# A recommender kernel on one core: history ids picked by a one-hot product on VectorE, user rows gathered first

## The chip, the cores and the metric

One Trainium2 chip, of which the kernel uses one core. The metric is the device time of that core in microseconds (us), the median of several executions. Times inside an execution come from one profiled execution. Engines are called PE (TensorE; PEld is its weight load), DVE (VectorE), ACT (ScalarE), POOL (GpSimd) and SP (SyncE), as the profile calls them; a q behind the name is the engine's own queue, from which DMAs are issued.

## What is computed

The reference scores 2048 samples of a recommender. Each sample has a user, an item, a category, a duration bucket, 25 + 3 dense features and a history of 200 ids. The history rows (64 wide) are scored against the item by a small network, weighted by a softmax and summed; the sum and all other features go through a three-layer network.

```python
u_emb = user_W[user_id]; i_emb = item_W[item_id]; c_emb = cat_W[item_category]; d_emb = dur_W[item_dur_bkt]
hist = hist_W[history_seq]                                  # 2048 x 200 x 64
tb = jnp.broadcast_to(i_emb[:, None, :], hist.shape)
h = relu(concat([hist, tb, hist * tb, hist - tb]) @ aW0 + ab0)
h = relu(h @ aW1 + ab1)
scores = where(history_seq == 0, -1e9, (h @ aW2 + ab2)[..., 0])
pooled = einsum('bl,bld->bd', softmax(scores), hist)
x = concat([u_emb, i_emb, c_emb, d_emb, user_dense, item_dense, pooled])
return sigmoid(relu(relu(x @ mW0 + mb0) @ mW1 + mb1) @ mW2 + mb2)
```

The history table has 62500 rows while ids are drawn up to 500000; an id past the table reads its last row. Most ids of a history are therefore that one row, and a sample has only some dozens of different rows to fetch.

## The kernel before

**Tiling.** Partition p of 128 holds the 16 samples 16p to 16p+15 (`hist_nat`: 16 histories of 200 ids on each partition). Each partition ranks its own 16 samples by how many ids are not the last row (L835 to L844); rank r of all partitions together is group r, so that the 128 samples of a group have histories of similar length. There are G = 16 groups, from long to short. `is_at[p, r, g]` is 1 where sample g of partition p has rank r.

**Fetching by rank.** The kernel gathers rows with indirect DMAs issued from POOL, one row per partition in each. By rank it gathers the histories (`hist_ids`, 16 gathers), the item rows and the user rows (`x_all`, 16 gathers each). Their row numbers are computed on VectorE: `hist_row` (L849), and `row_ids` by a product of `is_at` with the ids and a reduction (L862 to L871). POOL's order is: five memsets, 4 history gathers, 16 item gathers, 12 history gathers, 16 user gathers, then the main loop.

**Main loop.** A chunk is 8 history rows of each of the 128 samples of a group; a group has as many chunks as its longest history needs, and there are 112 chunks in all. For a chunk POOL issues up to 8 gathers of history rows into `hist_in` (four buffers), 844 altogether, all from line L352. It waits for the chunk's ids (`idx`, brought by SyncE from `rows_all`) and for ScalarE to have copied the buffer's rows out (`copied`). SyncE waits for each chunk's gathers, tells ScalarE (`landed`, L334) and loads the ids of the chunk four further on, once VectorE has sorted them. ScalarE copies the rows (L534, L540), TensorE transposes and multiplies them, VectorE multiplies by the item (`times_item`, L1031), takes the scores into an online softmax (`softmax`), and adds the weighted rows to the group's running sum (`sum_before`: the product `prod` at L1040 and its reduction at L1045).

**Once per group** VectorE does more, most of it in the group's second chunk: `pick_dense` (L1070, L1074) picks the 28 dense features of the rank from `dense_nat` by a product with `is_at` and a reduction; `prepare` (from L903) turns the next group's history ids into sort keys; and `sort_step` (from L926), once per chunk, takes the 8 largest keys into `rows_all` and `vals_all`. `masks` turns `vals_all` into two masks at the group's start. Setup, before the loop, sorts the first group, and runs an item network on TensorE and ScalarE that needs all item rows.

Of the kernel before, what the change touches and what calls it, by code (L numbers as in the profile page):

```python
# [21 lines left out]
I32 = mybir.dt.int32  # L22
ALU = mybir.AluOpType
ACT = mybir.ActivationFunctionType
AX = mybir.AxisListType

P = 128
# [11 lines left out]
def build(nc, a, out):  # L39
# [9 lines left out]
    NK = (G * MAXC + MAXC) * SLOTS  # L49
    NU, NI = a["user_W"].shape[0], a["item_W"].shape[0]  # L50
# [3 lines left out]
    FU, FI = a["user_dense"].shape[1], a["item_dense"].shape[1]  # L54
    M0, M1 = a["mW1"].shape

    X_USER, X_ITEM, X_UD = 0, D, 2 * D
# [17 lines left out]
    with ctx:  # L75
# [11 lines left out]
        hist_ids = sb("hist_ids", [P, G + 1, L], I32)  # L87
# [20 lines left out]
        place_i = sb("place_i", [P, G], I32)  # L108
        hist_row = sb("hist_row", [P, G], I32)
        is_at = sb("is_at", [P, G, G])  # L110
        picked = sb("picked", [P, 4, G, G])
        dense_nat = sb("dense_nat", [P, G, FU + FI])
        dense_pick = sb("dense_pick", [P, FU + FI, G])
# [22 lines left out]
        vals_all = sb("vals_all", [P, NK])  # L136
        keep_all = sb("keep_all", [P, NK])
        pen_all = sb("pen_all", [P, NK])
# [71 lines left out]

        ids_loaded = sem("ids_loaded")
# [5 lines left out]
        ranks_ready = sem("ranks_ready")  # L217
        hist0_gathered = sem("hist0_gathered")
        hist_gathered = sem("hist_gathered")
# [88 lines left out]
        N_CONST, N_WEIGHT, N_DENSE, N_TABLE, N_MLP = 4, 22, 2, 3, 12  # L308

        @block.sync  # L310
        def _(sp):
# [8 lines left out]
            sp.dma_start(dense_nat[:, :, 0:FU], grouped(a["user_dense"])).then_inc(dense_loaded, 16)  # L320
            sp.dma_start(dense_nat[:, :, FU:FU + FI], grouped(a["item_dense"])).then_inc(dense_loaded, 16)
# [28 lines left out]
        def _(pool):  # L350
# [19 lines left out]
            def history(g):  # L370
                rows(a["history"], hist_row[:, g:g + 1], hist_ids[:, g, :]
                     ).then_inc(hist_gathered if g else hist0_gathered, 16)

            for g in range(EARLY):
                history(g)
# [30 lines left out]
        def _(act):  # L406
            wt = a["aW0"]
            Wh, Wt, Wp, Wd = (wt[k * D:(k + 1) * D, :] for k in range(4))
            for k, name in enumerate(("user_id", "item_id", "item_category", "item_dur_bkt")):
                act.dma_start(raw_ids[:, k, :], a[name].rearrange("(p g) -> p g", g=G)).then_inc(ids_loaded, 16)  # L410
# [29 lines left out]
            mlp_loads += [(mw0[:, 0, :], a["mW0"][0:P, :]), (mw0[0:XB, 1, :], a["mW0"][M_UD:M_UD + XB, :])]  # L440
# [83 lines left out]
            act.wait_ge(side_gathered, 16 * G)  # L524
# [63 lines left out]

            act.activation(x_pe[:, 0:P], x_all[:, G, 0:P], ACT.Copy).then_inc(x_copied, 1)
# [3 lines left out]
            act.wait_ge(dense_step, G * 2 + 1)  # L593
# [212 lines left out]
        def _(dve):  # L806
# [20 lines left out]
            dve.memset(plan[:, :], DUMMY)  # L827
            dve.memset(last_score[:, G:G + 1], 0.0).then_inc(zeroed, 1)
            dve.wait_ge(zeroed, 1)


            for k in range(4):
# [13 lines left out]
            dve.tensor_scalar(count_i[:, :], ranked_i[:, :], G.bit_length() - 1, None, ALU.logical_shift_right)  # L846
            chain(dve.tensor_scalar(place_i[:, :], ranked_i[:, :], G - 1, None, ALU.bitwise_and))
            dve.tensor_copy(rank_count[:, :], count_i[:, :]).then_inc(counts_ready, 1)
            dve.tensor_scalar(hist_row[:, :], place_i[:, :], lanes[:, G:G + 1], None, ALU.add  # L849
                              ).then_inc(ranks_ready, 1)  # L850

            dve.wait_ge(ids_loaded, 64)
            sizes = (NU, NI, NC_, ND)
            for k in range(4):
                ins = dve.tensor_scalar(wrap_ids[:, k, :], raw_ids[:, k, :], 0.0, float(sizes[k]), ALU.is_lt, ALU.mult)
            chain(ins)
            chain(dve.tensor_tensor(wrap_ids[:, :, :], wrap_ids[:, :, :], raw_ids[:, :, :], ALU.add))
            for k in range(4):
                ins = dve.tensor_scalar(row_nat[:, k, :], wrap_ids[:, k, :], 0.0, float(sizes[k] - 1), ALU.max, ALU.min)
# [3 lines left out]
                is_at[:, :, :], ranked[:, :].rearrange("p (r o) -> p r o", o=1).broadcast_to([P, G, G]),  # L863
                rank_key[:, :].rearrange("p (o g) -> p o g", o=1).broadcast_to([P, G, G]), ALU.is_equal))
            for k in range(4):
                ins = dve.tensor_tensor(
                    picked[:, k, :, :], is_at[:, :, :],
                    row_nat[:, k, :].rearrange("p (o g) -> p o g", o=1).broadcast_to([P, G, G]), ALU.mult)
            chain(ins)
            chain(dve.tensor_reduce(rank_rows[:, :, :], picked[:, :, :, :], AX.X, ALU.add))  # L870
            dve.tensor_copy(row_ids[:, :, :], rank_rows[:, :, :]).then_inc(ids_ready, 1)  # L871
# [12 lines left out]
            dve.wait_ge(plan_ready, 1)  # L884

# [10 lines left out]
            PREP = 8  # L896
# [312 lines left out]
```

## Time and profile before

| | us |
|---|---|
| median of 2 executions | 1177.12 (1176.78 to 1177.47) |
| span of the profiled execution | 1176.6 |
| POOL busy | 873.3 |
| PE busy | 738.9 |
| VectorE busy | 634.9 |
| ScalarE busy | 398.8 |

The span runs from the first to the last instruction of the profiled execution; its own time is not listed apart, and the median of the runs is 0.5 us above the span. Busy time leaves out waits, semaphores and the issuing of DMAs, except that a gather from POOL is an instruction with a duration of its own. An engine's idle time is put down to what released it; "issue" is idle time in which the engine waited for nothing that the profile shows. The chain that ended last is followed back from the last instruction to whatever released each step.

### The profile page before, as it was taken

To read this page: it belongs to the slowest core of one execution; us is meant where nothing else is said; L and a number is where in the kernel's file an instruction comes from. 1 tells how busy PE (TensorE), PEld (TensorE's weight loads), DVE (VectorE), ACT (ScalarE), POOL (GpSimd) and SP (SyncE) were. 2 spreads that over 40 slices of the span, in tenths; PEclk is the share of its full clock that TensorE was granted. 3 is DMA by queue.
4 is the path that set the end of the run, shared out by engine and by line. 5 is a ranking of instruction groups with operands and counts; after the bars stand their busy time and mean duration, and the time that the engine had idled before them with its cause. 6 is when DMAs were issued, how large, how long until landed. Compare 5 with 4: busy or idle time off the path is not lost.

```text
span 1176.6 us, 15863 instructions
## 1 busy us (share of the span) xinstructions
PE 738.9 (63%) x2654; PEld 407.5 (35%) x2655; DVE 634.9 (54%) x1929; ACT 398.8 (34%) x838; POOL 873.3 (74%) x902
## 2 busy tenths in 40 slices
PE   1556566676665665766657567666666677757665
PEld 1243333334332332433324333333333343424343
DVE  7705446456464554645556464646465665646443
ACT  0213333333332333333333333333343333333333
POOL 7777777777777777777777777777777777777770
PEclk9758888888788788887788888888787887777787
DMA  7661141111111111121111111111111111111210
GB/s 113 56 27 27 26 27 26 26 27 25 27 26 26 26 26 26 27 26 27 26 27 26 26 26 26 26 26 27 26 26 26 27 25 27 26 26 26 27 26 5
DMA packets 55774, 33.70 MB, mean 29 GB/s; under 512 B 40035, under 2 KB 40983, under 8 KB 55767
## 3 DMA queue, kind: packets, MB, share of 16 engines
q0 software_dynamic: 28800, 30.40, 17.2%
q1 hardware_dynamic: 22048, 2.47, 1.6%
q10 hardware_dynamic: 4919, 0.76, 0.5%
q8 instruction: 2, 0.03, 0.0%
q14 instruction: 5, 0.04, 0.0%
HBM read 33.08 MB, written 0.01 MB: 28 GB/s over the span
## 4 chain that ended last, share of the span: by engine, by line
POOL 62%; issue 28%; POOLq 6%; DVE 1%; PE 1%; DMA 1%; ACT 0%; DVEq 0%; ACTq 0%; SPq 0%
POOL hist_in L352 58%; POOLq L395 5%; POOL x_all L352 2%; POOL hist_ids L352 1%; POOLq L397 1%; DMA hist_in<-in_hist_W,idx 1%; DVE scratch L835 0%; POOLq L387 0%; DVE row_count L836 0%; POOLq L391 0%; DMA hist_nat<-in_history 0%; POOLq L402 0%; PE psT L675 0%; POOLq L75 0%; POOLq L392 0%
## 5 line engine op out<-in xcount | busy, mean ns | idle before, releaser
L352 POOL DMA_INDIRECT hist_in<-in_hist_W,idx x844 | 816.9, 968 | 257.1 <-issue 255.6
L675 PE MATMUL psT<-ident,hist_pe 128*128 128x128 f32 x452 | 103.1, 369 | 297.9 <-ACT hist_pe L534 297.8
L1031 DVE TENSOR_TENSOR pT<-psT,itemT 128x512 f32<-128x512 f32 x113 | 78.1, 692 | 251.3 <-ACT hT L563 210.9
L675 PEld LDWEIGHTS psT<-ident,hist_pe 128*128 128x128 f32 x452 | 64.8, 180 | 347.9 <-ACT hist_pe L534 333.8
L746 PE MATMUL psL<-itemT,w_item 128*128 (+1 forms) x226 | 185.0, 915 | 0.0
L534 ACT ACTIVATE hist_pe<-hist_in 128x512 f32 (+1 forms) x113 | 71.0, 628 | 298.2 <-SPq L334 298.0
L752 PE MATMUL psL<-hT,w_hist 128*128 128x512 f32 x226 | 154.4, 771 | 0.0
L1045 DVE TENSOR_REDUCE rows_x<-prod 128x585 f32 x113 | 135.4, 1198 | 17.9 <-DVE prod L1040 15.5
L1040 DVE TENSOR_TENSOR prod<-rows_x,e 128x585 f32<-128x585 f32 x113 | 87.2, 772 | 90.8 <-ACT e L570 54.3
L776 PEld LDWEIGHTS psS<-w,h 128*128 128x128 f32 x448 | 101.5, 278 | 96.4 <-issue 96.4
L762 PE MATMUL psL<-h,w 128*64 128x256 f32 x448 | 73.1, 405 | 91.1 <-ACT h L553 91.1
L758 PE MATMUL psL<-pT,w_prod 128*128 128x512 f32 x224 | 120.6, 620 | 1.7 <-DVE pT L1031 1.4
L553 ACT ACTIVATE h<-psL,b 128x512 f32<-128x512 f32 x112 | 77.0, 687 | 102.0 <-PE psL L758 102.0
L570 ACT ACTIVATE e<-score,neg_max 128x9 f32<-128x9 f32 x112 | 34.0, 303 | 197.9 <-DVE neg_max L1059 195.8
L563 ACT ACTIVATE hT<-psT 128x512 f32<-128x512 f32 x112 | 66.9, 597 | 61.9 <-PE psT L675 59.8
L762 PEld LDWEIGHTS psL<-h,w 128*64 128x64 f32 x448 | 22.2, 135 | 186.2 <-ACT h L553 186.2
L776 PE MATMUL psS<-w,h 128*128 128x4 f32 x448 | 79.2, 282 | 0.0
L540 ACT ACTIVATE rows_x<-hist_in (+1 forms) x113 | 70.5, 624 | 0.8 <-DVE rows_x L1045 0.7
L1052 DVE SCALAR_TENSOR_TENSOR score<-psS,b,keep_all 128x8 f32<-128x8 f32 x112 | 25.1, 224 | 81.5 <-PE psS L776 81.5
L758 PEld LDWEIGHTS psL<-pT,w_prod 128*128 128x128 f32 x224 | 44.6, 214 | 55.7 <-issue 44.1
L746 PEld LDWEIGHTS psL<-itemT,w_item 128*128 128x128 f32 x226 | 53.3, 290 | 0.2
L560 ACT ACTIVATE h<-psL,b 128x256 f32<-128x256 f32 x112 | 51.5, 460 | 3.9 <-PE psL L762 3.7
(198 smaller groups left out, 763.7 us busy)
## 6 DMA issues: line engine op xcount, KB each, us to landing
hist_in<-in_hist_W,idx POOLq DMA_INDIRECT x844, 2.4
idx<-rows_all SPq DMA_DIRECT2D x116, 4.0 KB
hist_nat<-in_history SPq DMA_DIRECT2D x4, 400.0 KB, 4.6
hist_ids<-in_history,hist_row POOLq DMA_INDIRECT x16, 3.6
x_all<-in_item_W,row_ids POOLq DMA_INDIRECT x16, 5.3
x_all<-in_user_W,row_ids POOLq DMA_INDIRECT x16, 5.4
dense_nat<-in_user_dense SPq DMA_DIRECT2D x1, 200.0 KB, 6.2
mw<-in_mW ACTq DMA_DIRECT2D x1, 128.0 KB
```

The costliest lines, as they stand in the source:

```text
L352: return pool.indirect_dma_start(out=dst, out_offset=None, in_=table, in_offset=bass.IndirectOffsetOnAxis(ap=ids, axis=0))
L534: act.activation(hist_pe[:, :].rearrange("p (j d) -> p j d", d=D), rows_of(at), ACT.Copy).then_inc(copied, 1)
L553: act.activation(h1[:, :], psL1[:, :], ACT.Relu, bias=b0[:, :]).then_inc(h1_ready, 1)
L675: ins = pe.transpose(psT[:, q * P:(q + 1) * P], hist_pe[:, q * P:(q + 1) * P], ident[:, :])
L746: pe.matmul(psL1[:, :].rearrange("p (q n) -> p q n", q=PAIRS), w_item[:, :], item, start=True, stop=False)
L752: pe.matmul(psL1[:, :], w_hist[:, :], hT[:, :], start=False, stop=False)
L758: pe.matmul(psL1[:, :], w_prod[:, :], pT[:, :], start=False, stop=True).then_inc(l1_done, 1)
L762: ins = pe.matmul(psL2[u * 2 * H2:(u + 1) * 2 * H2, 0:2 * P], w1[:, :], h1[:, u * 2 * P:(u + 1) * 2 * P], start=True, stop=True)
L776: ins = pe.matmul(dst, h2[:, q * P:(q + 1) * P], w2[:, :].rearrange("p (u e) -> p u e", u=2), start=True, stop=True)
L1031: dve.tensor_tensor(pT[:, :].rearrange("p (q n) -> p q n", q=PAIRS), psT[:, :].rearrange("p (q n) -> p q n", q=PAIRS), item, ALU.mult).the ...
L1040: dve.tensor_tensor(prod[:, :, :], rows_x[:, bass.ds(other, 1), :, :].rearrange("p o j f -> p (o j) f"), e9[:, :].rearrange("p (j o) -> p ...
L1045: dve.tensor_reduce(rows_x[:, bass.ds(half, 1), SLOTS, :].rearrange("p o f -> p (o f)"), prod[:, :, :].rearrange("p j f -> p f j"), AX.X, ...
```

## The change

The histories are no longer gathered by rank. All 16 histories of a partition are in `hist_nat` already, so a group's ids are picked on VectorE: `hist_nat` (read with the sample as the innermost index) times the group's row of `is_at`, 3200 products on each partition, then a sum over the sample. This is now the head of `prepare`, so it runs once in the setup and once in each group but the last, in its second chunk.

The user rows are gathered in sample order, by ids that need no ranking, at the head of POOL's gathers, and lie beside the dense features in `x_nat` (64 + 28 = 92 features a sample). `pick_x` picks all 92 by the same kind of product as `pick_dense` did 28. User and item swap places in the network's input.

Three of POOL's five memsets go. `vals_all` shrinks to a buffer for two groups, cleared on VectorE; the masks are kept for one group only, at the same width. SyncE loads the first four chunks' ids before it waits for the totals rather than after. ScalarE no longer waits for the user rows at the end of the setup; VectorE does.

```diff
 # POOL
-            pool.memset(vals_all[:, :], LAST_KEY)
             pool.memset(rows_x[:, :, :, :], 1.0)
-            pool.memset(hist_in[:, :, :, :], 0.0)
-            pool.memset(rows_all[:, :], LAST)
-            pool.memset(hist_ids[:, G, :], LAST).then_inc(pool_zeroed, 1)
+            pool.memset(hist_in[:, :, :, :], 0.0).then_inc(pool_zeroed, 1)
             pool.wait_ge(pool_zeroed, 1)
-            pool.wait_ge(ranks_ready, 1)
-            EARLY = 4
...
-            for g in range(EARLY):
-                history(g)
+            pool.wait_ge(users_ready, 1)
+            for g in range(G):
+                rows(a["user_W"], user_ids[:, g:g + 1], x_nat[:, g, 0:D]).then_inc(side_gathered, 16)
             pool.wait_ge(ids_ready, 1)
             for g in range(G):
                 rows(a["item_W"], row_ids[:, 1, g:g + 1], x_all[:, g + 1, X_ITEM:X_ITEM + D]).then_inc(emb_gathered, 16)
-            for g in range(EARLY, G):
-                history(g)
-            for g in range(G):
-                rows(a["user_W"], row_ids[:, 0, g:g + 1], x_all[:, g + 1, X_USER:X_USER + D]).then_inc(side_gathered, 16)
...
 # SyncE
+            for p in range(DEPTH):
+                sp.wait_ge(sorted_, p + 1)
+                sp.dma_start(idx[p][:, :], rows_all[:, p * SLOTS:(p + 1) * SLOTS]).then_inc(idx_loaded[p], 16)
             sp.wait_ge(slots_ready, 3)
...
-            for p in range(DEPTH):
-                sp.wait_ge(sorted_, p + 1)
-                sp.dma_start(idx[p][:, :], rows_all[:, p * SLOTS:(p + 1) * SLOTS]).then_inc(idx_loaded[p], 16)
...
 # VectorE, setup
+            dve.wait_ge(user_loaded, 16)
+            chain(dve.tensor_scalar(user_wrap[:, :], raw_ids[:, 0, :], 0.0, float(NU), ALU.is_lt, ALU.mult))
+            chain(dve.tensor_tensor(user_sum[:, :], user_wrap[:, :], raw_ids[:, 0, :], ALU.add))
+            dve.tensor_scalar(user_ids[:, :], user_sum[:, :], 0.0, float(NU - 1), ALU.max, ALU.min
+                              ).then_inc(users_ready, 1)
...
 # VectorE, prepare
-                ids = hist_ids[:, bass.ds(g, 1), :].rearrange("p o l -> p (o l)")
+                ids = hist_ids[:, :]
+                dve.wait_ge(prep_step, step0)
+                dve.tensor_tensor(hist_pick[:, :, :], hist_nat[:, :, :].rearrange("p g l -> p l g"),
+                                  is_at[:, bass.ds(g, 1), :].broadcast_to([P, L, G]), ALU.mult
+                                  ).then_inc(prep_step, 1)
+                dve.wait_ge(prep_step, step0 + 1)
+                dve.tensor_reduce(ids, hist_pick[:, :, :], AX.X, ALU.add).then_inc(prep_step, 1)
...
 # VectorE, pick_dense becomes pick_x
-                dve.tensor_tensor(dense_pick[:, :, :], dense_nat[:, :, :].rearrange("p g f -> p f g"),
-                                  is_at[:, bass.ds(g, 1), :].broadcast_to([P, FU + FI, G]), ALU.mult
+                dve.tensor_tensor(x_pick[:, :, :], x_nat[:, :, :].rearrange("p g f -> p f g"),
+                                  is_at[:, bass.ds(g, 1), :].broadcast_to([P, FN, G]), ALU.mult
                                   ).then_inc(dense_step, 1)
                 dve.wait_ge(dense_step, g * 2 + 2)
-                dve.tensor_reduce(x_all[:, bass.ds(g + 1, 1), X_UD:X_POOL].rearrange("p o f -> p (o f)"),
-                                  dense_pick[:, :, :], AX.X, ALU.add).then_inc(dense_step, 1)
+                dve.tensor_reduce(x_all[:, bass.ds(g + 1, 1), X_USER:X_POOL].rearrange("p o f -> p (o f)"),
+                                  x_pick[:, :, :], AX.X, ALU.add).then_inc(dense_step, 1)
```

## Rows read from the trace of the kernel before

**Rows 1.** The page: the span, and busy time by engine (busy us, share, instructions).

```profile
span 1176.6 us, 15863 instructions
PE 738.9 (63%) x2654; PEld 407.5 (35%) x2655; DVE 634.9 (54%) x1929; ACT 398.8 (34%) x838; POOL 873.3 (74%) x902
```

**Rows 2.** The page: the chain that ended last, shares of the span by engine.

```profile
POOL 62%; issue 28%; POOLq 6%; DVE 1%; PE 1%; DMA 1%; ACT 0%; DVEq 0%; ACTq 0%; SPq 0%
```

**Rows 3.** Groups by line, POOL: xcount, busy us and mean ns, idle before by releaser.

```profile
L352 POOL DMA_INDIRECT hist_in<-in_hist_W,idx x844 | 816.9, 968 | 257.1 <-issue 255.6 <-ACT rows_x L540 1.2 <-ACT hist_pe L534 0.3
L352 POOL DMA_INDIRECT hist_ids<-in_history,hist_row x16 | 15.7, 983 | 9.6 <-DVE hist_row L849 5.0 <-issue 4.6
```

**Rows 4.** Timeline, POOL, setup and end: start us, duration us, instruction, idle before.

```profile
4.65 2.24 POOL L361 MEMSET hist_in<- 128x2048 f32 x1
...
15.82 1.09 POOL L352 DMA_INDIRECT hist_ids<-in_history,hist_row  x1 [5.00 <-DVE hist_row L849]
...
76.63 0.94 POOL L352 DMA_INDIRECT hist_in<-in_hist_W,idx  x1 [0.30 <-issue]
...
1149.38 0.95 POOL L352 DMA_INDIRECT hist_in<-in_hist_W,idx  x1 [0.30 <-issue]
```

**Rows 5.** The tile hist_in: duration ns min/median/max, first and last start.

```profile
L352 POOL DMA_INDIRECT hist_in<-in_hist_W,idx x844: 940/945/1669, 76.6 to 1149.4; - x169
```

**Rows 6.** Waits, all engines: engine and line, releaser, us in total, times, longest.

```profile
ACT hist_pe L534 <- SPq L334: 298.0, 94, 11.9
```

**Rows 7.** Timeline, POOL, at two picks of the loop.

```profile
104.56 0.94 POOL L352 DMA_INDIRECT hist_in<-in_hist_W,idx  x1 [0.30 <-issue]
...
266.27 1.67 POOL L352 DMA_INDIRECT hist_in<-in_hist_W,idx  x1 [0.30 <-issue]
```

**Rows 8.** Timeline, VectorE, at the same two picks.

```profile
103.59 1.19 DVE L1045 TENSOR_REDUCE rows_x<-prod 128x585 f32 x1
...
104.76 0.97 DVE L1070 TENSOR_TENSOR dense_pick<-dense_nat,is_at 128x448 f32<-128x448 f32 x1
...
266.22 0.95 DVE L1070 TENSOR_TENSOR dense_pick<-dense_nat,is_at 128x448 f32<-128x448 f32 x1
```

**Rows 9.** Timeline, ScalarE: first load of ids, first instruction of the loop.

```profile
0.78 0.41 ACTq L410 DMA_DIRECT2D raw_ids<-in_user_id  x1
...
87.88 0.63 ACT L534 ACTIVATE hist_pe<-hist_in 128x512 f32<-128x512 f32 x1 [11.89 <-SPq L334]
```

**Rows 10.** DMA issues by line: count, KB each, median us to landing.

```profile
raw_ids<-in_user_id ACTq DMA_DIRECT2D x1, 8.0 KB, 3.6
```

**Rows 11.** Timeline, VectorE, in the setup.

```profile
14.66 0.23 DVE L849 TENSOR_SCALAR hist_row<-place_i,lanes 128x16 int32<-128x16 int32 x1
...
28.14 0.39 DVE L903 TENSOR_SCALAR key_wrap<-hist_ids 128x200 f32<-128x200 int32 x1 [1.55 <-issue]
...
31.76 0.17 DVE L928 TENSOR_SCALAR rows_all<-top 128x8 f32 x1 [0.17 <-DVE top L926]
```

**Rows 12.** Groups by line and shape, VectorE, columns as in rows 3.

```profile
L1045 DVE TENSOR_REDUCE rows_x<-prod 128x585 f32 x113 | 135.4, 1198 | 17.9 <-DVE prod L1040 15.5
L1040 DVE TENSOR_TENSOR prod<-rows_x,e 128x585 f32<-128x585 f32 x113 | 87.2, 772 | 90.8 <-ACT e L570 54.3 <-issue 36.5
...
L1070 DVE TENSOR_TENSOR dense_pick<-dense_nat,is_at 128x448 f32<-128x448 f32 x16 | 15.4, 960 | 0.0
...
L1074 DVE TENSOR_REDUCE x_all<-dense_pick 128x448 f32 x16 | 9.9, 620 | 2.6 <-DVE dense_pick L1070 2.6
...
L916 DVE TENSOR_TENSOR key<-key_row,pen_pad 128x200 f32<-128x200 f32 x16 | 6.0, 373 | 0.5
...
L836 DVE TENSOR_REDUCE row_count<-scratch 128x4 f32<-128x800 f32 x4 | 3.9, 986 | 0.1
...
L870 DVE TENSOR_REDUCE rank_rows<-picked 128x64 f32<-128x1024 f32 x1 | 1.2, 1220 | 0.0
```

More of the change, by code:

```diff
@@ L86, in build @@
         hist_nat = sb("hist_nat", [P, G, L], I32)
-        hist_ids = sb("hist_ids", [P, G + 1, L], I32)
+        hist_pick = sb("hist_pick", [P, L, G])
+        hist_ids = sb("hist_ids", [P, L])
+        user_ids = sb("user_ids", [P, G], I32)
+        user_wrap = sb("user_wrap", [P, G])
+        user_sum = sb("user_sum", [P, G])
         raw_ids = sb("raw_ids", [P, 4, G], I32)
@@ L135, in build @@
         rows_all = sb("rows_all", [P, NK], I32)
-        vals_all = sb("vals_all", [P, NK])
-        keep_all = sb("keep_all", [P, NK])
-        pen_all = sb("pen_all", [P, NK])
+        vals_two = sb("vals_two", [P, 2 * LW])
+        keep = sb("keep", [P, LW])
+        pen = sb("pen", [P, LW])
         pen_pad = sb("pen_pad", [P, L])
@@ L845, in _ @@
             chain(dve.tensor_copy(ranked_i[:, :], ranked[:, :]))
[L846 to L847 removed]
+            chain(dve.tensor_scalar(count_i[:, :], ranked_i[:, :], G.bit_length() - 1, None, ALU.logical_shift_right))
             dve.tensor_copy(rank_count[:, :], count_i[:, :]).then_inc(counts_ready, 1)
[L849 to L852 removed]
+            dve.wait_ge(ids_loaded, 48)
             sizes = (NU, NI, NC_, ND)
[L854 removed]
+            for k in range(1, 4):
                 ins = dve.tensor_scalar(wrap_ids[:, k, :], raw_ids[:, k, :], 0.0, float(sizes[k]), ALU.is_lt, ALU.mult)
             chain(ins)
[L857 to L858 removed]
+            chain(dve.tensor_tensor(wrap_ids[:, 1:4, :], wrap_ids[:, 1:4, :], raw_ids[:, 1:4, :], ALU.add))
+            for k in range(1, 4):
                 ins = dve.tensor_scalar(row_nat[:, k, :], wrap_ids[:, k, :], 0.0, float(sizes[k] - 1), ALU.max, ALU.min)
@@ L862, in _ @@
             chain(dve.tensor_tensor(
-                is_at[:, :, :], ranked[:, :].rearrange("p (r o) -> p r o", o=1).broadcast_to([P, G, G]),
+                is_at[:, 0:G, :], ranked[:, :].rearrange("p (r o) -> p r o", o=1).broadcast_to([P, G, G]),
                 rank_key[:, :].rearrange("p (o g) -> p o g", o=1).broadcast_to([P, G, G]), ALU.is_equal))
-            for k in range(4):
+            for k in range(1, 4):
                 ins = dve.tensor_tensor(
-                    picked[:, k, :, :], is_at[:, :, :],
+                    picked[:, k, :, :], is_at[:, 0:G, :],
                     row_nat[:, k, :].rearrange("p (o g) -> p o g", o=1).broadcast_to([P, G, G]), ALU.mult)
             chain(ins)
-            chain(dve.tensor_reduce(rank_rows[:, :, :], picked[:, :, :, :], AX.X, ALU.add))
-            dve.tensor_copy(row_ids[:, :, :], rank_rows[:, :, :]).then_inc(ids_ready, 1)
+            chain(dve.tensor_reduce(rank_rows[:, 1:4, :], picked[:, 1:4, :, :], AX.X, ALU.add))
+            dve.tensor_copy(row_ids[:, 1:4, :], rank_rows[:, 1:4, :]).then_inc(ids_ready, 1)
             dve.wait_ge(setup_pe, 1)
@@ L884, in _ @@
             dve.wait_ge(plan_ready, 1)
+            total = dve.value_load(plan[0:1, 32 + G:33 + G], min_val=G * MIN_CHUNKS, max_val=G * MAXC)
+            chain(dve.tensor_scalar(rows_all[:, bass.ds(total * SLOTS, 2 * DEPTH * SLOTS)],
+                                    ident[:, 0:2 * DEPTH * SLOTS], 0.0, float(LAST), ALU.mult, ALU.add))
             chain(dve.tensor_scalar(before_slots[:, :], psX[0:G, 2 * P:2 * P + 1], float(SLOTS), None, ALU.mult))
@@ L933, in sort_step, with masks @@
                 dve.sem_inc(sorting, 1)
-            def masks(before, n0, k_end):
-                span = bass.ds(before * SLOTS, L)
+            def masks(col, n0, k_end):
+                vals = vals_two[:, bass.ds(col, LW)]
                 dve.wait_ge(sort_chain, k_end * 3)
-                dve.tensor_scalar(pen_all[:, span], vals_all[:, span], LAST_KEY, ABSENT, ALU.is_le, ALU.mult
+                dve.tensor_scalar(pen[:, :], vals, LAST_KEY, ABSENT, ALU.is_le, ALU.mult
                                   ).then_inc(prep_step, 1)
-                dve.tensor_scalar(pen_pad[:, :], vals_all[:, span], PAD_KEY / 2 - 1, MASKED, ALU.is_gt, ALU.mult
+                dve.tensor_scalar(pen_pad[:, 0:LW], vals, PAD_KEY / 2 - 1, MASKED, ALU.is_gt, ALU.mult
                                   ).then_inc(prep_step, 1)
                 dve.wait_ge(prep_step, n0 + 2)
-                dve.tensor_tensor(pen_all[:, span], pen_all[:, span], pen_pad[:, :], ALU.add
+                dve.tensor_tensor(pen[:, :], pen[:, :], pen_pad[:, 0:LW], ALU.add
                                   ).then_inc(prep_step, 1)
                 dve.wait_ge(prep_step, n0 + 3)
-                dve.tensor_scalar(keep_all[:, span], pen_all[:, span], 0.0, None, ALU.is_equal
+                dve.tensor_scalar(keep[:, :], pen[:, :], 0.0, None, ALU.is_equal
                                   ).then_inc(prep_step, 1)
@@ L1105, in _ @@
                 acc = finish(g, start, before, g * 2)
-                masks(before, steps, load_before(dve, g + 1))
+                masks(dve.snap((g % 2) * LW), steps, load_before(dve, g + 1))
                 start_score(g, steps + 4)
@@ L1115, in _ @@
                 times_item(g, before + 1)
-                softmax(before)
+                softmax(before, 0)
                 t = dve.snap(before + 1)
```

78 lines of the change are left out of this document (39 added, 39 removed).

## The prediction

> **What bounds the kernel now.** I read the busy line first: POOL is busy for 873.3 of 1176.6 us, more than any other engine, though 74% alone proves nothing [rows 1]. The chain of work that ended last settles it: 62% of the span lies on POOL and 28% is "issue", the pause of an engine that waits for nothing the profile shows [rows 2]. The groups of POOL's instructions say what that is: 844 gathers of history rows, 816.9 us busy, and in front of them 257.1 us idle, of which 255.6 is that same pause, about 0.30 us each. Only 1.5 us of waiting for another engine is left [rows 3]. So POOL runs one unbroken line of gathers, from the first at 15.82 us to the last at 1149.38 us, and the remaining 26 us are the work behind the last one [rows 4]. A gather costs 0.945 (median) + 0.30 = 1.25 us of the kernel's time [rows 3, 5]. The compute engines have room: ScalarE stands idle 298.0 us before its copy of gathered rows, waiting until SyncE reports them landed [rows 6]; over 112 chunks that is 2.7 us each.
>
> So three questions decide: how many gathers POOL issues, when it starts, and what lengthens one. The last shows in two timelines read side by side. The gather at 266.27 took 1.67 us instead of 0.945 [rows 7]. The pick of dense features on VectorE, a tensor_tensor with two inputs in SBUF, had started at 266.22, 0.05 us before it, and ended at 267.17 [rows 8]. Normal length plus (end of the tensor_tensor - start of the gather - about 0.17) gives this 1.67. The counter-examples stand beside it. The gather at 104.56 started inside a reduction (103.59 to 104.78), which has one input, and took 0.94; the pick that began 0.20 us after that gather's start did not lengthen it either [rows 7, 8]. I read: a gather that starts while a two-input SBUF instruction of VectorE runs is held until that instruction is nearly over, and POOL's line has no slack to swallow it.
>
> **What the change removes on POOL.** The 16 gathers of history rows go: 15.7 us busy + 4.6 us pause = 20.3 us [rows 3]. The 16 user gathers stay, but stand first and need only the user ids. The id load is issued at 0.78 [rows 9] and takes 3.6 us to land [rows 10]: 4.4 us. Three small VectorE steps follow, at the 0.23 us of the like one at 14.66, with 0.03 between: 5.2. From that step's end (14.89) to the first gather (15.82) passed 0.93 [rows 4, 11]: the first gather comes at 6.1 instead of 15.82, 9.7 us earlier. POOL's memset of hist_in ends at 6.9 today with a removed one ahead of it [rows 4], so it isn't later than the ids by more than a few tenths. Item ids are ready at about 20 us as now, while user gathers last until 6.1 + 16 x 1.25 = 26: they cover it. Removed: 30.0 us.
>
> **What it adds on VectorE.** Each group gets a one-hot product over 16 x 200 = 3200 elements (hist_pick), its reduction, and the pick of features widened from 16 x 28 = 448 to 16 x 92 = 1472 elements (x_pick).
> Rates come from rows of two sizes [rows 12]. Read in order, a tensor_tensor takes 373 ns for 200 elements and 772 ns for 585: 1.04 ns an element and 0.17 us fixed. A reduction takes 986 ns for 800 and 1220 for 1024: 1.05 ns and 0.15 us. Read with a stride it is dearer: the dense pick, which reads 112 bytes apart, takes 960 ns for 448, (960 - 166)/448 = 1.77 ns; the reduction of prod, 260 bytes apart, (1198 - 150)/585 = 1.79. Both new products read strided (800 and 368 bytes apart). No row has these strides; the two that are strided agree, so I take 1.77 and keep 1.04 as the lower end. hist_pick: 3200 x 1.77 + 0.17 = 5.84 us (lower end 3.49). x_pick: 1472 x 1.77 + 0.17 = 2.77 us (1.69). The reductions read in order: 3.5 us and 1.7 us against 0.6. Together 12.2 us more VectorE time in a group, some 195 us on top of 634.9 [rows 1]; it would still be busy for about two thirds of the span.
> The Trainium skill ("VectorE: DVE Perf Modes", section "The TRN2 errata") gives an fp32 tensor_tensor as (N+151)/0.96 ns, 3.49 us for N = 3200, as if order of reading did not matter; the dense pick measured 0.96 us where that formula gives an estimate of 0.62. By it the sum would be that of the lower end, a rival below.
>
> **What that does to POOL.** Both new products have two SBUF inputs and outlast a whole gather period of 1.25 us, so each must meet a gather's start. The first gather to start inside waits for the rest. It starts on average 0.625 us in, and about 0.15 is given back: hist_pick holds POOL 5.84 - 0.625 - 0.15 = 5.07 us, x_pick 2.0 us. By the same reading today's pick of 0.96 us costs (0.81 squared / 2)/1.25 = 0.26 on average. Sixteen times: 81.1 for hist_pick (15 in the loop, the first in the setup, where POOL is in its item gathers) and 32.0 - 4.2 = 27.8 for x_pick. Phase sets the ends: an unlucky start costs up to 5.6 and 2.5, a lucky one 4.5 and 1.4. The holds fall on the bounding engine, so none of them is hidden.
> Beyond 0.73 us no row shows a hold, since nothing longer with two inputs ran beside a gather. The Trainium skill ("SBUF — State Buffer", section "SBUF: two separate sides") says that VectorE and GpSimd share one port pair as an exclusive lock: an operation in a 2-port mode, or with two SBUF inputs against a GpSimd operation that reads SBUF, keeps it for the whole instruction. The rows agree up to 0.73 us of hold; by the page the full 5.07 and 2.0 are paid, 1256 us; by a hold that ends at 0.73 the time would be 1166.
>
> **What else moves.** The first group's sort starts at 28.14 and has its first ids at 31.9 [rows 11]; hist_pick and its reduction push that to 41. POOL reaches the history gathers at 6.1 + 32 x 1.25 + 5.1 = 51, where today it is 76.63 [rows 4], so the ids are there, with the first four id loads no longer behind gathers_to. Without the hold the cover would be only some 3 us. Setup on ScalarE ends at 87.88 - 11.89 = 76.0 [rows 9]; the item gathers end 10 us later than today, so it moves to 86, near the old start of compute. POOL needs the first buffer back at 51 + 40 = 91: free, 0 to 4 us of risk in the first group. Later, 12.2 us more of VectorE in a group's second chunk delays scoring, not the gathers, while POOL is up to four chunks ahead; the slack of a seven-chunk group is 7 x 2.7 = 19 us, and a POOL slower by 7 us adds to it. Queued behind the picks on VectorE are the next group's sort and the next chunk's item product; SyncE needs that sort only for ids four chunks on. I cost both at nothing. User gathers that overlap the counting steps may be held too: 0 to 2 us, taken as nothing. Masks keep their width, and the memsets moved cost tenths.
>
> **The sum.** 1176.6 - 30.0 + 81.1 + 27.8 = 1255.5 us of span, and the median lies 0.5 above the profiled span: 1256. With the phases and the risks of the first group, 1235 to 1275.
>
> **Rivals.**
> - No hold by these instructions: the products run beside the gathers as a reduction does. Then only the removal counts: 1177.1 - 30.0 = 1147, faster. It decides if a two-input instruction blocks a gather not at all when it reads strided or integer data. Against it: the dense pick is strided and held the gather at 266.27. Chance 0.07.
> - A hold that has an end of its own at the 0.73 us seen: 32 x 0.73 - 4.2 - 30.0 = -10.8, so 1166, within 2%. It decides if the long products are given up to POOL in between. Nothing in the rows speaks for it but that they end there. Chance 0.05.
> - Strides cost nothing at these sizes: holds of 3.49 - 0.775 = 2.7 and 0.9 us, 43 + 15 - 4 - 30 = +24: 1201, slower by 2.0%. Against it are both strided rows. Chance 0.08, split evenly over the 2% line.
> - VectorE's long stretch in the second chunk becomes late for POOL as well (its buffers or its sorted ids): each of 15 groups would add up to 12.2 - 7.1 = 5 us, up to 1331. It decides if scoring falls over three chunks behind the gathers. For it: the stretch is longer than a gather of ten us; against it: the slack above. Chance 0.08.
> - The forecast, 0.72.
>
> **Numbers.** Faster by over 2%: 0.07. Within 2% (about what a measurement of this kernel can tell from no change): 0.05 + 0.04 = 0.09. Slower: 0.72 + 0.08 + 0.04 = 0.84. The range of 8 in 10 takes the forecast's 1235 to 1275, the stride rival at 1201 below and the near part of the late-VectorE rival above: 1200 to 1285. Left out are no hold, the short hold, and that rival's upper half.
>
> **What would show it.** First gather near 6 us, history gathers from near 51 us: the removal. hist_pick at about 5.8 us and x_pick at 2.8 us: the rates. Under each of them one gather of about 6 us (0.945 + 5.07) and 2.9 us, 32 long ones in all, and the mean gather near 1.1 us: the hold. POOL's waits for ScalarE still near 1.5 us: no new wait. It is wrong if gathers under hist_pick keep 0.945 us, or if POOL's idle time before gathers is no longer mostly the 0.30 us pause.

## The result, and the profile after

The changed kernel takes 1262.39 us (median of 2 runs, 1260.28 to 1264.51) where the kernel before takes 1177.12: a ratio of 1.0717, 95% interval 1.0681 to 1.0752. It is 7% slower.

The page of the kernel after, span and busy time, answers to [rows 1]:

```profile
span 1258.5 us, 15861 instructions
...
PE 755.9 (60%) x2654; PEld 406.7 (32%) x2655; DVE 835.7 (66%) x1961; ACT 398.1 (32%) x838; POOL 964.1 (77%) x883
...
POOL 48%; issue 23%; DVE 13%; PE 6%; POOLq 5%; DMA 3%; ACT 2%; DVEq 2%; ACTq 0%; SPq 0%
```

VectorE (DVE) has 200.8 us more to do and POOL 90.8 us more, although POOL has 19 instructions fewer. The last line is the chain that ended last, as [rows 2]: VectorE, 1% of it before, now has 13%. POOL's groups by line and shape, columns as in [rows 3], say where the time sits:

```profile
L355 POOL DMA_INDIRECT hist_in<-in_hist_W,idx x844 | 924.6, 1095 | 257.2 <-issue 253.6 <-ACT rows_x L530 2.1 <-ACT hist_pe L524 1.5
L355 POOL DMA_INDIRECT x_all<-in_item_W,row_ids x16 | 20.4, 1274 | 4.9 <-issue 4.6 <-DMA idx<-rows_all 0.3
L355 POOL DMA_INDIRECT x_nat<-in_user_W,user_ids x16 | 16.1, 1004 | 7.2 <-issue 4.6 <-DVE user_ids L825 2.6
```

The same 844 gathers of history rows take 107.7 us longer, and the idle time in front of them is the same to 0.1 us, against [rows 3]. So POOL doesn't wait for anything new; its instructions themselves are longer. POOL's timeline of the kernel after, columns as in [rows 4], shows which:

```profile
6.20 1.21 POOL L355 DMA_INDIRECT x_nat<-in_user_W,user_ids  x1 [2.62 <-DVE user_ids L825]
...
27.15 6.22 POOL L355 DMA_INDIRECT x_all<-in_item_W,row_ids  x1 [0.30 <-issue]
...
52.40 0.94 POOL L355 DMA_INDIRECT hist_in<-in_hist_W,idx  x1 [0.30 <-issue]
...
98.79 1.26 POOL L355 DMA_INDIRECT hist_in<-in_hist_W,idx  x1 [0.30 <-issue]
100.35 0.94 POOL L355 DMA_INDIRECT hist_in<-in_hist_W,idx  x1 [0.31 <-issue]
101.60 2.61 POOL L355 DMA_INDIRECT hist_in<-in_hist_W,idx  x1 [0.30 <-issue]
104.52 0.95 POOL L355 DMA_INDIRECT hist_in<-in_hist_W,idx  x1 [0.30 <-issue]
105.77 6.11 POOL L355 DMA_INDIRECT hist_in<-in_hist_W,idx  x1 [0.30 <-issue]
112.18 0.94 POOL L355 DMA_INDIRECT hist_in<-in_hist_W,idx  x1 [0.30 <-issue]
...
1232.95 0.94 POOL L355 DMA_INDIRECT hist_in<-in_hist_W,idx  x1 [0.30 <-issue]
```

VectorE's timeline beside it, the second chunk of the first group, as [rows 8]:

```profile
98.46 0.77 DVE L1042 TENSOR_TENSOR prod<-rows_x,e 128x585 f32<-128x585 f32 x1 [0.65 <-ACT e L560]
99.38 1.22 DVE L1047 TENSOR_REDUCE rows_x<-prod 128x585 f32 x1
...
100.57 2.88 DVE L1072 TENSOR_TENSOR x_pick<-x_nat,is_at 128x1472 f32<-128x1472 f32 x1
103.61 1.69 DVE L1076 TENSOR_REDUCE x_all<-x_pick 128x1472 f32 x1 [0.16 <-DVE x_pick L1072]
105.21 5.89 DVE L898 TENSOR_TENSOR hist_pick<-hist_nat,is_at 128x3200 f32<-128x3200 int32 x1
111.14 3.48 DVE L902 TENSOR_REDUCE hist_ids<-hist_pick 128x200 f32<-128x3200 f32 x1
```

Read the pair. The gather at 105.77 starts 0.56 us after hist_pick and ends at 111.88, 0.78 after hist_pick's end at 111.10; 0.94 + (111.10 - 105.77 - 0.17) = 6.10, measured 6.11. The gathers at 98.79 (during prod) and 101.60 (during x_pick) are longer by about the same rule (1.21 and 2.62 by it, 1.26 and 2.61 measured). Those at 100.35 and 104.52 started before x_pick and hist_pick did, or during a reduction, and keep 0.94.

**Where 81.9 us of span came from.** POOL's loop starts 24.2 us earlier (52.40 against 76.63) and the stretch from the last gather's start to the end is 1.7 us shorter; the loop's gathers cost 107.7 us more and the pauses 0.1: -24.2 - 1.7 + 107.8 = +81.9. The excess of each gather over 0.944 us, put to the instruction of VectorE that ran when it started (all gathers, from the two timelines), gives the holds by cause:

| us held, in all (gathers) | before | after |
|---|---|---|
| hist_pick | - | 83.6 (16) |
| dense_pick, then x_pick | 2.8 (5) | 26.8 (16) |
| prod | 14.6 (58) | 21.3 (62) |
| the first user gathers | - | 0.8 (3) |
| all, with the smaller ones | 20.8 | 134.4 |

The +113.6 between the two sums is, to 0.2 us, the 107.7 of the loop with the 5.3 of the item gather at 27.15 and the 0.8 of the user gathers.

### The profile page after: what moved, and what is told of

Its sections match the earlier page's. It is cut to its first block, busy times and chain, and to the rows that moved or that the text cites. A ratio compares the mean times of both kernels' runs of the same rounds, so it can differ in the third digit from the quotient of the medians.

```text
span 1258.5 us, 15861 instructions
## 1 busy us (share of the span) xinstructions
PE 755.9 (60%) x2654; PEld 406.7 (32%) x2655; DVE 835.7 (66%) x1961; ACT 398.1 (32%) x838; POOL 964.1 (77%) x883
## 4 chain that ended last, share of the span: by engine, by line
POOL 48%; issue 23%; DVE 13%; PE 6%; POOLq 5%; DMA 3%; ACT 2%; DVEq 2%; ACTq 0%; SPq 0%
POOL hist_in L355 45%; POOLq L384 3%; DVE hist_pick L898 3%; DMA hist_in<-in_hist_W,idx 2%; DVE hist_ids L902 2%; POOL x_all L355 1%; DVE x_pick L1072 1%; POOL x_nat L355 1%; DVE prod L1042 1%; PE psL L736 1%; PE psT L665 1%; PE psL L748 1%; DVE rows_x L1047 1%; DVE pT L1033 1%; ACT hist_pe L524 1%
## 5 line engine op out<-in xcount | busy, mean ns | idle before, releaser
L355 POOL DMA_INDIRECT hist_in<-in_hist_W,idx x844 | 924.6, 1095 | 257.2 <-issue 253.6
L665 PE MATMUL psT<-ident,hist_pe 128*128 128x128 f32 x452 | 99.2, 358 | 220.6 <-ACT hist_pe L524 220.5
L748 PE MATMUL psL<-pT,w_prod 128*128 128x512 f32 x224 | 139.5, 708 | 132.9 <-DVE pT L1033 132.1
L736 PE MATMUL psL<-itemT,w_item 128*128 (+1 forms) x226 | 168.9, 841 | 0.0
L752 PE MATMUL psL<-h,w 128*64 128x256 f32 x448 | 81.0, 443 | 92.9 <-ACT h L543 92.9
L766 PEld LDWEIGHTS psS<-w,h 128*128 128x128 f32 x448 | 95.1, 262 | 86.7 <-issue 86.7
L898 DVE TENSOR_TENSOR hist_pick<-hist_nat,is_at 128x3200 f32<-128x3200 int32 x16 | 95.3, 5954 | 1.2 <-issue 1.2
L766 PE MATMUL psS<-w,h 128*128 128x4 f32 x448 | 75.0, 273 | 0.0
L902 DVE TENSOR_REDUCE hist_ids<-hist_pick 128x200 f32<-128x3200 f32 x16 | 55.8, 3486 | 0.5
```

Source lines behind the costliest of these rows:

```text
L355: return pool.indirect_dma_start(out=dst, out_offset=None, in_=table, in_offset=bass.IndirectOffsetOnAxis(ap=ids, axis=0))
L665: ins = pe.transpose(psT[:, q * P:(q + 1) * P], hist_pe[:, q * P:(q + 1) * P], ident[:, :])
L736: pe.matmul(psL1[:, :].rearrange("p (q n) -> p q n", q=PAIRS), w_item[:, :], item, start=True, stop=False)
L748: pe.matmul(psL1[:, :], w_prod[:, :], pT[:, :], start=False, stop=True).then_inc(l1_done, 1)
L752: ins = pe.matmul(psL2[u * 2 * H2:(u + 1) * 2 * H2, 0:2 * P], w1[:, :], h1[:, u * 2 * P:(u + 1) * 2 * P], start=True, stop=True)
L766: ins = pe.matmul(dst, h2[:, q * P:(q + 1) * P], w2[:, :].rearrange("p (u e) -> p u e", u=2), start=True, stop=True)
```

## The experiments

Theory A is the prediction's: a gather that starts while VectorE runs an instruction with two inputs in SBUF is held until that instruction is nearly over. Its rivals B and C, as the expectations word them, put the cost on VectorE's added time instead of on the two inputs. All edits are to the kernel after, unless said otherwise; access patterns are shortened in the diffs.

**One input of hist_pick in PSUM (hist_psum).** The one-hot row is copied to a PSUM bank first, and hist_pick reads it there; the product, its length and its reading order stay. The bank comes from giving the setup's item network one PSUM tile in turn instead of two, and letting the logits share another tile.

```diff
+                dve.tensor_copy(psP[:, 0:G], is_at[:, g]).then_inc(onehot, 1)
+                dve.wait_ge(onehot, g + 1)
                 dve.tensor_tensor(hist_pick[:, :, :], hist_nat "p g l -> p l g",
-                                  is_at[:, g].broadcast_to([P, L, G]), ALU.mult)
+                                  psP[:, 0:G].broadcast_to([P, L, G]), ALU.mult)
```

> The changed kernel, but the one-hot row that multiplies the histories is first copied (16 elements) into a PSUM bank, so that hist_pick has one SBUF and one PSUM input. It reads and writes as many elements as before. To free the bank, the logit's column shares another tile and the item network in the setup uses one PSUM tile in turn. Theory A (a gather that starts while a VectorE instruction with two SBUF inputs runs is held until it ends): the 16 gathers of 6.1 to 6.2 us fall back to 0.94, 16 x 5.23 = 84 us go, span about 1175 against 1258.5; hist_pick itself stays at 5.9 us. Theory B (VectorE's added work makes buffers and ids late for POOL): its work is the same, so about 1258. Theory C (any VectorE traffic in SBUF slows gathers in proportion): about 1258, at most a half of the loss back, 1215.

Measured: 1183.19 us, ratio to the kernel before 1.0051 (1.0025 to 1.0077). VectorE's timeline of this kernel, at the same product:

```profile
105.78 5.89 DVE L903 TENSOR_TENSOR hist_pick<-hist_nat,psP 128x3200 f32<-128x3200 int32 x1
```

POOL's timeline of the same kernel, at the loop's start and beside that product:

```profile
54.92 0.94 POOL L357 DMA_INDIRECT hist_in<-in_hist_W,idx  x1 [7.82 <-issue]
...
106.15 0.94 POOL L357 DMA_INDIRECT hist_in<-in_hist_W,idx  x1 [0.30 <-issue]
107.40 0.95 POOL L357 DMA_INDIRECT hist_in<-in_hist_W,idx  x1 [0.30 <-issue]
108.65 0.95 POOL L357 DMA_INDIRECT hist_in<-in_hist_W,idx  x1 [0.30 <-issue]
109.91 0.95 POOL L357 DMA_INDIRECT hist_in<-in_hist_W,idx  x1 [0.31 <-issue]
111.16 0.94 POOL L357 DMA_INDIRECT hist_in<-in_hist_W,idx  x1 [0.30 <-issue]
```

hist_pick is as long as before, and five gathers start inside it without losing anything. 79 of the 85 us go, with no VectorE time saved: the hold is shown, and it goes with the second SBUF input. The two kernels agree with this in another instruction: the product by the item (tile pT) has one input in PSUM and lasts 0.69 us, and none of the 40 gathers that start inside it before, nor of the 56 after, is lengthened.

The profiled span is 1179.7 us, 4.7 above the 1175 expected. The pause in front of the loop's first gather is 7.82 us where the kernel after has 0.30: POOL now stands there before the first ids have landed, which has its own experiment below. Later pauses add 1.3 us, and the other holds, prod's above all (15.1 us here), take some 4 us off.

**VectorE busier without a second input (sum_twice).** The reduction of hist_pick, 3.49 us with one input, is done twice.

```diff
                 dve.tensor_reduce(ids, hist_pick[:, :, :], AX.X, ALU.add).then_inc(prep_step, 1)
+                dve.wait_ge(prep_step, step0 + 2)
+                dve.tensor_reduce(ids, hist_pick[:, :, :], AX.X, ALU.add).then_inc(prep_step, 1)
```

> The changed kernel with the sum over hist_pick (one input, 3.49 us) done twice: 16 x 3.49 = 56 us more VectorE work in the same place, behind the same wait. Theory A: no holds more, 1258 to 1265. Theory B: later by up to 15 x 3.5 = 52 us, 1290 to 1311. Theory C: in proportion to VectorE's added time (113 us of longer gathers came with 201 us), about 1290.

Measured: 1255.65 us, ratio 1.0664 (1.0624 to 1.0703). POOL's group of history gathers in it:

```profile
L355 POOL DMA_INDIRECT hist_in<-in_hist_W,idx x844 | 918.1, 1088 | 258.6 <-issue 252.2 <-ACT rows_x L530 6.4
```

VectorE has 54.9 us more and the kernel is no slower than the kernel after; POOL's idle time before its gathers is 258.6 us against 257.2. So neither VectorE's total nor the length of its stretch in the second chunk costs anything here, and a one-input reduction of 3.5 us beside gathers is free. It came out 7 us faster than the kernel after: the holds by prod are 12.6 us here against 21.3. What shifts them is open; the moment at which prod meets a gather is the likely cause.

**The same product in four pieces (hist_pieces).** Each piece covers 50 ids.

```diff
+                for part in range(4):
+                    cut = slice(part * (L // 4), (part + 1) * (L // 4))
-                dve.tensor_tensor(hist_pick[:, :, :], ...)
+                    ins = dve.tensor_tensor(hist_pick[:, cut, :], ...)
```

> The changed kernel with hist_pick cut into four instructions of 50 ids (800 products) each, 1.6 us apiece. Theory A: the hold ends with each instruction, a held gather gets through in between and runs on for 0.8 us, and after the 0.30 us pause the next one is held by what is left of the next piece. Per group about 1.0 + 3 x 0.4 = 2.2 us instead of 5.23: 16 x 3.0 = 48 us less, about 1210; no gather over 2.3 us under these pieces. Theory B: 0.5 us more VectorE work in a group, 1258 to 1266. Theory C: the same traffic, 1258.

Measured: 1204.71 us, ratio 1.0231 (1.0163 to 1.0299): 58 us less than the kernel after, and too near 2% to say on which side of it against the kernel before. Its group of pieces on VectorE (by line and shape):

```profile
L900 DVE TENSOR_TENSOR hist_pick<-hist_nat,is_at 128x800 f32<-128x800 int32 x64 | 98.0, 1594 | 1.2 <-issue 1.2
```

POOL's timeline of this kernel, beside the first group's pieces in the loop, from 106.86 to 112.93:

```profile
107.43 1.78 POOL L355 DMA_INDIRECT hist_in<-in_hist_W,idx  x1 [0.30 <-issue]
109.52 1.20 POOL L355 DMA_INDIRECT hist_in<-in_hist_W,idx  x1 [0.30 <-issue]
111.02 1.19 POOL L355 DMA_INDIRECT hist_in<-in_hist_W,idx  x1 [0.30 <-issue]
112.51 1.19 POOL L355 DMA_INDIRECT hist_in<-in_hist_W,idx  x1 [0.30 <-issue]
```

The hold ends with the instruction that makes it: the gather runs between two pieces, and the next one meets the next piece late. A group's four pieces hold 1.6 us together (26.1 us in all; 2.2 a group was expected) where the one product held 5.2. Almost the same VectorE time, 98.0 us against 95.3, costs POOL a third.

**The product read in order (hist_order).** hist_pick is written as [sample, id], and the reduction reads it with a stride.

```diff
-        hist_pick = sb("hist_pick", [P, L, G])
+        hist_pick = sb("hist_pick", [P, G, L])
...
-                dve.tensor_reduce(ids, hist_pick[:, :, :], AX.X, ALU.add)
+                dve.tensor_reduce(ids, hist_pick "p g l -> p l g", AX.X, ALU.add)
```

> The changed kernel with the product written in the order of hist_nat (read and written in order) and the sum reading with a stride instead. VectorE's total stays: product 3.5 us instead of 5.95, sum 5.9 instead of 3.49. Theory A: only the two-input instruction counts, its hold shrinks by 2.45 us, 16 x 2.45 = 39 us less: about 1219. Theories B and C: total work unchanged, 1258. That a strided read costs 1.77 ns an element: product 3.5, sum 5.9.

Measured: 1225.71 us, ratio 1.0409 (1.036 to 1.0458). Its groups on VectorE by line and shape:

```profile
L903 DVE TENSOR_REDUCE hist_ids<-hist_pick 128x200 f32<-128x3200 f32 x16 | 94.3, 5893 | 0.6
...
L898 DVE TENSOR_TENSOR hist_pick<-hist_nat,is_at 128x3200 f32<-128x3200 int32 x16 | 55.7, 3482 | 1.2 <-issue 1.2
```

The same view of the kernel after, with the pick of the features:

```profile
L898 DVE TENSOR_TENSOR hist_pick<-hist_nat,is_at 128x3200 f32<-128x3200 int32 x16 | 95.3, 5954 | 1.2 <-issue 1.2
...
L902 DVE TENSOR_REDUCE hist_ids<-hist_pick 128x200 f32<-128x3200 f32 x16 | 55.8, 3486 | 0.5
L1072 DVE TENSOR_TENSOR x_pick<-x_nat,is_at 128x1472 f32<-128x1472 f32 x16 | 45.3, 2828 | 0.0
L1076 DVE TENSOR_REDUCE x_all<-x_pick 128x1472 f32 x16 | 27.0, 1686 | 2.5 <-DVE x_pick L1072 2.5
```

The stride's cost only moves from the product to the sum; the two together are the same to 1.1 us. Yet 37 us are gained, because the long one is now the reduction, which holds nobody: hist_pick's holds fall from 83.6 to 44.3 us, 2.8 each. It is 7 us above what was expected, and a 7.3 us wait for the first ids stands before this kernel's loop.

**The other products too (both_psum, all_psum).** both_psum reads x_pick's one-hot row from PSUM as well. all_psum also puts the softmax weights `e` there, which ScalarE writes and prod reads; then no long product has two SBUF inputs.

```diff
-        e9 = sb("e9", [P, SLOTS + 1])
+        e9 = psP[:, 64:65 + SLOTS]
...
                 dve.tensor_tensor(x_pick[:, :, :], x_nat "p g f -> p f g",
-                                  is_at[:, g].broadcast_to([P, FN, G]), ALU.mult)
+                                  psP[:, 32:32 + G].broadcast_to([P, FN, G]), ALU.mult)
```

> As hist_psum, and x_pick too takes its one-hot row from PSUM. Theory A: the 27.3 us by which x_pick still lengthened 16 gathers in hist_psum go as well: span about 1152 against hist_psum's 1179.7. Since the first history gather there waited 7.8 us for its ids, no gain is left in the setup beyond that. Theory B (work on VectorE): no change from hist_psum, 1180.

> As both_psum, and ScalarE writes the softmax weights e to PSUM, so that prod, the two-input product of every chunk, has a PSUM input as well. Theory A: the 15 us of gathers lengthened under prod go: about 1137. A rival on this run alone: with POOL faster, the chain through VectorE becomes the bound in some groups, and POOL's idle time before gathers rises above 266 us; then 1140 to 1155. Theory B: 1180.

Measured: both_psum 1159.24 us, ratio 0.984 (0.981 to 0.9869); all_psum 1147.27, ratio 0.9731 (0.9705 to 0.9758). both_psum's profiled span, 1157.2, is 5 us above the 1152 expected: no gather under x_pick is held any more, but POOL's pauses before its gathers rise to 270.2 us, from 266.0 in hist_psum, with 9.6 us now in front of the first. POOL's group of history gathers in all_psum:

```profile
L357 POOL DMA_INDIRECT hist_in<-in_hist_W,idx x844 | 798.7, 946 | 274.3 <-issue 267.9 <-ACT rows_x L532 5.8 <-ACT hist_pe L526 0.6
```

POOL's timeline of all_psum, at its two long pauses:

```profile
52.64 0.94 POOL L357 DMA_INDIRECT hist_in<-in_hist_W,idx  x1 [6.10 <-issue]
...
133.10 0.94 POOL L357 DMA_INDIRECT hist_in<-in_hist_W,idx  x1 [10.13 <-issue]
```

A gather is down to its bare 946 ns, and all holds together are 3.2 us. But pauses rise from 257.2 to 274.3 us: 6.1 us before the first ids, 10.1 us in the first group. The 1137 expected was counted down from hist_psum, where the first of these waits stands already; the profiled span of 1146.4 misses it by 9 us, and the second wait accounts for that. It is the outcome that the expectation names as a rival: idle time above 266 us and 1140 to 1155. The kernel after has neither wait: held, POOL came to both places later.

**The kernel before, with `e` in PSUM only (before_e_psum).** The diff is the first pair of lines above, and the bank.

> The kernel before, with nothing of the change, but e in PSUM (and the freed bank for it). Theory A: the hold is in the kernel before as well, and the 14.6 us of gathers lengthened under prod go: 1162 to 1164 against 1177. Theories B and C: no work less on VectorE, 1177.

Measured: 1163.69 us, ratio 0.9868 (0.9843 to 0.9892). POOL's group in it, beside [rows 3]:

```profile
L353 POOL DMA_INDIRECT hist_in<-in_hist_W,idx x844 | 802.1, 950 | 257.2 <-issue 253.9 <-ACT rows_x L541 3.0 <-ACT hist_pe L535 0.3
```

The 14.6 us that prod's holds add up to are the 14.6 us between the medians, 1178.29 and 1163.69: the tally of holds is worth its face value in time, and the kernel before had been paying it as well.

**What the first ids wait for (spread_rows, items_sooner).** Most user and item ids lie past their tables and are clipped to the last row, so that most rows of such a gather are one and the same. spread_rows is all_psum with these ids scaled into the tables instead of clipped; its user and item rows are not the reference's. items_sooner is all_psum with another order: 8 user gathers, the 16 item gathers, 8 user gathers.

```diff
 # spread_rows (the item ids likewise)
-            dve.tensor_scalar(user_ids[:, :], user_sum[:, :], 0.0, float(NU - 1), ALU.max, ALU.min)
+            dve.tensor_scalar(user_ids[:, :], user_sum[:, :], 0.124, 0.0, ALU.mult, ALU.max)
 # items_sooner
-            for g in range(G):
+            for g in range(8):
                 rows(a["user_W"], user_ids[:, g:g + 1], x_nat[:, g, 0:D])
...
+            for g in range(8, G):
+                rows(a["user_W"], user_ids[:, g:g + 1], x_nat[:, g, 0:D])
```

> all_psum, but the user and item ids are scaled into the tables (times 0.124) where the kernel clips them to the last row; so the gathered user and item rows are not the reference's, and nearly all of a gather's 128 rows differ instead of most being the table's last row. Theory: those gathers land late (5.6 to 6.2 us against 2.5 for history rows) and fill the DMA engines up to 0.9 because most descriptors read one and the same row. Then they land in about 2.5 us, the DMA share from 10 to 50 us falls to about a third, and the 6.1 us wait for the first ids at the start of the history gathers goes: 1140 against 1146.4, or 1146 if the later wait at 133 us takes it back. Rival: the engines are filled by the weight loads and the small packets beside them; then nothing changes.

> all_psum with POOL's setup in another order: 8 user gathers, the 16 item gathers, the other 8 user gathers. The item network of the setup needs all item rows; they land some 10 us sooner, so the first chunk is scored sooner. If the 10.1 us that POOL waited at 133 us in all_psum come from a first group that starts late, that wait shrinks by up to 10 us: 1136 to 1141 against 1146.4. If they come from VectorE's work in the first group alone, 1146.

Measured: spread_rows 1139.29 us, ratio 0.9647 (0.9628 to 0.9666). The DMA issues by line (count, median us to landing) of all_psum:

```profile
x_all<-in_item_W,row_ids POOLq DMA_INDIRECT x16, 7.4
```

The same of spread_rows:

```profile
x_all<-in_item_W,row_ids POOLq DMA_INDIRECT x16, 2.4
```

The window of 30 to 40 us of all_psum (busy us of PE, PEld, DVE, ACT and POOL with counts, then the granted clock, the DMA share and GB/s):

```profile
30.00:40.00 10.00, 0.43 (x3) 0.14 (x1) 9.44 (x10) 2.11 (x4) 7.56 (x9) 1.00 0.94 72
```

And that window of spread_rows:

```profile
30.00:40.00 10.00, 3.79 (x16) 3.49 (x16) 9.27 (x15) 1.53 (x3) 7.56 (x9) 0.90 0.12 26
```

With different rows the same gathers land in 2.4 us instead of 7.4 and the DMA engines are 0.12 busy instead of 0.94; the loop then starts at 46.92 with only the 0.30 us pause before it. So the wait for the first ids was a small load behind DMA engines filled with repeated rows. The later wait stays, 8.9 us at 125.68, so it has another cause, which the last lines of this section show.

Measured: items_sooner 1133.22 us, ratio 0.9601 (0.9584 to 0.9618), 4.0% faster than the kernel before. POOL's group of history gathers in it:

```profile
L357 POOL DMA_INDIRECT hist_in<-in_hist_W,idx x844 | 798.5, 946 | 258.6 <-issue 253.5 <-ACT rows_x L534 4.9 <-ACT hist_pe L528 0.3
```

POOL's timeline of items_sooner, at the loop's start:

```profile
47.36 0.94 POOL L357 DMA_INDIRECT hist_in<-in_hist_W,idx  x1 [0.30 <-issue]
```

Both waits are gone, apart from 0.67 and 1.38 us. Why the first one went is not shown: the rows still repeat, and the DMA engines are 0.96 busy from 30 to 40 us.

The later one is a wait for a buffer. ScalarE's timeline of all_psum, in the first group:

```profile
90.57 0.63 ACT L526 ACTIVATE hist_pe<-hist_in 128x512 f32<-128x512 f32 x1
...
124.98 0.27 ACT L562 ACTIVATE psP<-score,neg_max 128x9 f32<-128x9 f32 x1 [18.61 <-DVE neg_max L1066]
...
131.04 0.63 ACT L532 ACTIVATE rows_x<-hist_in  x1 [0.30 <-DVE rows_x L1052]
```

The copy at 131.04 is the fourth chunk's and frees the buffer that POOL needs next; it ends at 131.67 and POOL goes on at 133.10. In spread_rows the same copy ends at 124.25 and POOL goes on at 125.68, 1.43 us behind it as well. Before that copy ScalarE waited 18.61 us for VectorE, whose long stretch stands in the second chunk. In items_sooner the item rows come earlier, ScalarE's first copy starts at 75.69 instead of 90.57, and the fourth chunk's copy ends at 116.37, just before POOL needs the buffer: of the 10.1 us a pause of 0.67 is left. Which of the two, the late start or the long stretch, costs how much was not separated.

## Why the prediction came out as it did

Forecast: 1256 us, range 1200 to 1285; measured 1262.4. The span is 3.0 us above the forecast's 1255.5, and the median lies 3.9 above the profiled span, where 0.5 was taken from the kernel before. The profiled run itself took 1260.28, 1.8 above its span; the rest is the difference between the two runs.

- **Removal, right.** First gather at 6.20 (forecast 6.1), 16 gathers gone, loop from 52.40 (51). Of these 1.4 us, 0.8 are three user gathers held in the counting steps, which were taken as nothing of 0 to 2.
- **Rates, right.** hist_pick 5.95 us (5.84), x_pick 2.83 (2.77), reductions 3.49 and 1.69 (3.5 and 1.7). The lower end, strides that cost nothing, fell: hist_order has 3.48 us in order against 5.95. The Trainium skill's formula ("VectorE: DVE Perf Modes", section "The TRN2 errata") gives 3.49 for 3200 elements; the trace agrees for the product in order, and for the strided one the measurement decides.
- **The hold, right, and past 0.73 us.** It reaches 5.28 us at 27.15. The rivals "no hold" and "a hold that ends at 0.73" fell with the first timeline, and hist_psum shows the cause. The Trainium skill ("SBUF — State Buffer", section "SBUF: two separate sides") has the shared port pair locked for the whole instruction; the runs agree, with 5.23 us on average out of 5.95, and nothing once one input lay in PSUM.
- **Phase of x_pick, mis-sized.** I took a mean over all phases, 2.0 us each and 27.8 in the sum against today's 4.2; it is 1.68 each, 26.8 - 2.8 = 24.0. Over the 16 groups the first gather inside x_pick starts 0.98 us in, not 0.625. The timelines of the first group show a likely reason: x_pick follows prod at a set distance, and a gather that prod has held (98.79) fixes when the next ones start; the first inside x_pick (101.60) comes 1.03 us in. hist_pick was near: 5.23 each, 83.6 against 81.1.
- **prod, missing.** This step failed. The sum held only the new products; but prod has two SBUF inputs too, runs 113 times, and 0.77 us of it cost 14.6 us before and 21.3 after. The +6.7 is the largest error of the sum. The row that tells of this cost stood in [rows 12]; I applied my own rule to the picks alone. But the rule with a mean phase would not have given the 6.7: it makes (0.62 squared / 2)/1.25 = 0.15 us of each prod, some 17 us in either kernel and no difference. What changed is how the gathers fall on prod (62 held after against 58, and each longer), and that moves from kernel to kernel: 12.6 us in sum_twice, 15.1 in hist_psum. No run shows what sets it.
- **The order of the first ids, wrong.** "So the ids are there" at 51, with a cover of some 3 us without the hold: hist_psum has POOL waiting 7.8 us for them. The step let the id loads cost what they cost in an idle moment; they queue behind gathers that fill the DMA engines. In the kernel after, POOL comes 5.3 us later by the hold in the setup, the DMA engines are 0.64 busy from 30 to 40 us against 0.93 in hist_psum, and no wait is left. The forecast paid nothing for this error, by luck.
- **Late VectorE, small as taken, but partly by the hold.** POOL waits 3.6 us for ScalarE (1.5 before), and sum_twice adds 3.5 us per group at no cost. With the holds gone, 10.1 us of waiting for a buffer appear in the first group: the slack that I counted was there partly because POOL was slow, and the rival of a late VectorE comes true in part once POOL is fast.

Span: +2.5 (hist_pick) - 3.8 (x_pick) + 6.7 (prod) + 0.8 (users) - 1.7 (tail) - 1.5 (smaller holds) = +3.0, the whole miss of the span. That it is so small is partly luck: errors of +10.0 and -7.0 us cancel.

## What to carry to other kernels

Where POOL's gathers set the end, look on VectorE for instructions with two SBUF inputs before counting their time: each costs POOL about its own length less what had passed when a gather came, and the remedy is one operand in PSUM, pieces, or moving the length into a one-input reduction. Apply such a rule to every instruction that it fits, the old ones too. When the bound engine gets faster, look again at the first loads and the buffers that it waits for: what its slowness covered comes out as a wait.

## What was not expected of the hardware

- A gather is held only if it starts after the product; one that starts first keeps 0.94 us (104.52, 0.69 us before hist_pick). But a one-input instruction may reach into a running gather: the three user gathers at 6.20, 7.72 and 9.22 took 1.20 to 1.21 us. VectorE's timeline of the kernel after has this beside the first:

```profile
6.73 0.57 DVE L831 TENSOR_SCALAR scratch<-hist_nat 128x800 f32<-128x800 int32 x1
```

  It takes 0.57 us for 800 elements, 0.71 ns each, where the prediction has 1.04 from [rows 12], and begins 0.53 us after the gather. The next gather, at 10.73, has no such instruction begin inside it and took 0.94, and the other eight kernels with this setup repeat all four. No experiment took the instruction away, so that it is the cause is likely and not shown. That one input costs POOL nothing is thus shown for reductions, not for every one-input instruction.
- One operand in PSUM cost VectorE nothing: hist_pick 5.93 us against 5.95, prod 766 ns against 771.
- Gathers whose rows are mostly one row filled the DMA engines (0.94 against 0.12 busy) and landed three times later than gathers of different rows. What in the memory makes them slow was not tried.
